# A gated cross-attention block in which the output projection is moved out of the loop over heads

## The chip, the core and the metric

The kernel runs on one core of one Trainium2 chip. The metric is the device time of one execution in microseconds. The core has a matmul engine (PE), whose weight loads are told apart in the profile as PEld, a vector engine (DVE), a scalar engine (ACT), GpSimd (POOL) and a queue engine (SP) that issues the transfers between device memory and on-chip memory. PE sums into eight PSUM banks of 128 partitions x 512 fp32 columns, and DVE and ACT read them.

## The reference

One block of a model with gated cross-attention. Cut to what is computed (the shapes are B = 2, S = 512 queries, 1024 keys, D = 1024, H = 32 heads of DH = 128):

```python
x = x + tanh(g_xattn[0]) * xattn(layernorm(x), ctx_4096, mask, bias, Wq, Wk, Wv, Wo)
x = x + tanh(g_ffn[0])   * ffn(layernorm(x), Wq', Wr, aux_keys, aux_values, Wvd, Wvu, Wu1, bu1, Wu2, ...)

def xattn(hidden_q, hidden_kv, mask, bias, Wq, Wk, Wv, Wo):
    q, k, v = (heads of) hidden_q @ Wq, hidden_kv @ Wk, hidden_kv @ Wv
    score = where(mask, einsum('bqhd,bkhd->bhqk', q, k) / sqrt(DH) + bias, -inf)
    ctx = einsum('bhqk,bkhd->bqhd', softmax(score), v)
    return ctx.reshape(b, lq, h * dh) @ Wo

def ffn(h, ...):
    query = h @ Wq'.T                                    # 64 wide
    router = (query @ Wr.T) @ (aux_keys @ Wr.T).T / sqrt(48) + log_rel
    top8 of 256 slots by router; w = softmax(query . aux_keys / 8 + log_rel over these 8)
    aux_out = (w @ aux_values) @ Wvd.T @ Wvu.T
    u = clip(0.5 * log1p(var(h)) / mean(log1p(var(h))) + 2.5 * sigmoid(gelu(h @ Wu1.T + bu1) @ Wu2.T + bu2), 0, 5)
    gate = sigmoid(gate_w1 * clip((u - 0.5) / 1.5, 0, 1) + gate_bias); gate = 0 where gate < 0.05
    return h + gate * aux_out
```

The mask keeps only the keys past the valid length, at most the last quarter of the 1024. The mean inside u runs over all 1024 tokens, so that no token's gate is known before the last token's variance is.

## The kernel before

The kernel reads the mask first and picks one of three programs by how wide the window of kept keys is. With these inputs it is the first, which the code calls `TIGHT`: 192 keys for each of the two batch elements (`KW`). The 1024 tokens are eight tiles of 128 (`T`), four to a batch element (`QT`). Every fp32 product that is to be exact is made of three passes over halves: each operand is split in a high part `HI` (rounded to fp32r, a copy on ACT, L2088) and a low part `LO` (the rest, a subtraction on DVE, `less`, L857), and PE takes high x high, high x low and low x high. So a product over 8 chunks of 128 rows is 24 matmuls.

Start: x and the windows of the context are loaded, normalised, transposed and split (`xnT_p`, `ctxT_n`). Then `run_paired` (L377) runs head 0, a hardware loop of 6 turns of 5 heads, and head 31. All engines run the same sequence of heads, each its own part, tied by semaphores. In one head, by PE's code (`head`, L1878):

- the first part: the scores of eight tiles (3 matmuls of 192 columns each, in two banks `score_half` in turn), and between them the value projection of this head (`v_mms`, 24 matmuls of 384 columns into `proj_ps[0]`) and the output projection of the head before (`out_p`, L1809: 16 groups of three matmuls of 512 columns, in `proj_ps[1]` and `head_ps` in turn). Scores for tile t wait until DVE has read tile t-2. DVE adds the bias and takes the row maximum (`score`, L1215; L1222), ACT takes the exponential and the row sum (`exp`, L2359), and DVE adds each of the 16 output groups, times 1/sum and the tanh of the gate, to the residual y (`add_p`, L1176). Among these DVE and ACT split the key and the query weights of the next head.
- the second part: V is turned, the unnormalised probabilities are turned (`turn_p`, three blocks of keys in two banks), P x V is summed for both batch elements (`pv`), and between them lie the key projection (24 matmuls of 384 columns) and the query projection (48 of 512) of the next head, as four fills of 18 matmuls.

After the last head (`rest`), the last head's output projection, a second layernorm and the feed-forward part run in two halves of four tiles, and the result is stored.

SP issues all transfers in the order of its code, each after a wait for what frees its buffer (`when`). In a head (`head` in `attend_tight`, L627) these are: the next Wk and Wq (512 KB each), bias tiles 4 and 5 (96 KB each; four slots), the next Wv, bias tiles 6 and 7, this head's Wo, and bias tiles 0 to 3 of the next head. In the last head, L597 to L608 (`load_tail`) stand after that: the 15 loads of the feed-forward part. POOL masks each bias tile when it has come (L783).

Of the kernel before, what the change touches and what calls it, by code (L numbers as in the profile page):

```python
# [32 lines left out]
ALU = mybir.AluOpType  # L33
# [9 lines left out]
P = 128  # L43
# [12 lines left out]
def program(nc, x, ctx_in, bias, mask, g_xattn, g_ffn, Wq, Wk, Wv, Wo, ffn_Wq, ffn_Wr, ffn_keys, ffn_values,  # L56
# [24 lines left out]
    TAIL = KW - P  # L81
    TK = B * KW
# [11 lines left out]
    x1_t = x1.rearrange("(t p) d -> p t d", p=P)  # L94
    x_t = x.rearrange("b (t p) d -> b p t d", p=P)
# [79 lines left out]
    mask_n = at("mask_n", part(VV, 0, 1.5), [P, T, KW], U8)  # L175
    ident = at("ident", place(0.5), [P, P])
# [63 lines left out]
    with ExitStack() as stack:  # L240
# [31 lines left out]

        def probs_tile(t):
            return probs_n[:, t % QT, t // QT * KW:(t // QT + 1) * KW]
# [78 lines left out]
        F_LOADS = {"x": QT, "small": 8, "rows": 2}  # L353
        dve_step = sem("dve_step")
# [79 lines left out]

        FILLS = [(0, 1), (2, 3), (4, 5, 6), (7, 8), (9, 10), (11, 12), (13, 14), (15, 16)]
# [19 lines left out]
        marks = {mode: {} for mode in (TIGHT, PAIRED, GENERAL)}  # L455
        INIT_STEPS = 2
# [13 lines left out]
        def _(sp):  # L470
# [142 lines left out]
            def attend_tight():  # L613
# [12 lines left out]

                def head(g, last):  # L627
                    if not last:
                        when(weight_lo["v"], g + 1)
                        load_weight("k", g + 1)  # L630
                        when(weight_lo["q"], g + 1)
                        when(weight_lo["o"], g)
                        load_weight("q", g + 1)
                    next_bias(g, 4)
# [6 lines left out]
                    if not last:  # L641
                        when(weight_lo["q"], g + 2)
                    else:
                        when(weight_lo["q"], H)
                        when(weight_lo["o"], H - 1)
                    load_weight("o", g)
                    if not last:
                        for t in range(T, T + 4):
                            next_bias(g, t)
                    else:  # L650
                        load_tail()
# [21 lines left out]
                head(H - 1, True)  # L673

# [64 lines left out]
            with sp.If(mode == TIGHT):  # L739
                follow(TIGHT)  # L740
                attend_tight()
                rest(True)
# [12 lines left out]
        def _(pool):  # L755
# [42 lines left out]

            def rest(paired):
# [11 lines left out]
            with pool.If(mode == TIGHT):  # L811
                follow(TIGHT)
                attend_tight()
                rest(True)
# [14 lines left out]
        def _(dve):  # L829
# [363 lines left out]
            def attend_tight():  # L1193
# [30 lines left out]

                def v_all(g):
                    dve.wait_ge(v_hi, g + 1)
                    less(v_n[:, LO, :, :].rearrange("p t d -> p (t d)"), turn_ps[0][:, 0:TK],
                         v_n[:, HI, :, :].rearrange("p t d -> p (t d)")).then_inc(v_lo, 1)

                def pT_tile(g, n):  # L1230
                    dve.wait_ge(pT_hi, TT * g + n + 1)
                    less(pT[:, n % 2, LO, :], turn_ps[n % 2][:, :], pT[:, n % 2, HI, :]).then_inc(pT_lo, 1)

                def head(g, first, last):
                    if not first:
                        out_p(g - 1, 1)
                    for i in range(2 * YG):
                        if i % 2 == 0:
                            score(g, i // 2)
                        if not first:  # L1240
                            add_p(g - 1, i)
                        if not last and i == 3:
                            weight("k", g + 1)
                        if not last and i == 7:
                            weight("q", g + 1)
                    v_all(g)
                    make_coef_p(g)

                    def fill(n):
                        if last:  # L1250
                            for k in FILLS_PAIRED[n]:
                                take(k)

                    fill(0)
                    pT_tile(g, 0)
                    pT_tile(g, 1)
# [3 lines left out]
                    if not last:  # L1260
                        kq(g + 1, 0)
                    pT_tile(g, 2)
                    weight("o", g)
                    fill(2)
                    if not last:
                        kq(g + 1, 1)
                    fill(3)
                    if not last:
                        kq(g + 1, 2)
                    out_p(g, 0)  # L1270
# [33 lines left out]
                run_paired(dve, head)  # L1304

# [150 lines left out]
            with dve.If(mode == TIGHT):  # L1456
                follow(TIGHT)
                attend_tight()
                rest(True)
# [12 lines left out]
        def _(pe):  # L1472
# [347 lines left out]
            def attend_tight():  # L1820
# [14 lines left out]
                def v_mms(g, ns, first=False):  # L1835
                    if ns[0] == 0:
                        pe.wait_ge(weight_lo["v"], g + 1)
                        pe.wait_ge(kq_lo, 1 if first else 3 * g + 3)
                    for n in ns:
                        mm = project(proj_ps[0], "v", ctxT_n, slice(0, TK), n)  # L1840
# [3 lines left out]
                def start_group(k):  # L1844
                    if k >= 4:
                        pe.wait_ge(start_lo, k - 3)
                    if 8 <= k < 14:
                        tile = (k - 8) // 2
# [731 lines left out]
```

## Time and profile before

| | us |
|---|---|
| median of 3 runs | 1409.5 (1404.14 to 1410.3) |
| profiled execution, its own time | 1409.61 |
| span of its trace | 1407.4 |
| mean granted PE clock | 0.981 |
| busy PE, PEld | 1335.8, 1107.5 |
| busy DVE, ACT, POOL | 912.2, 493.7, 201.6 |
| start, up to the first scores of head 0 | 67.05 |
| head 0 | 29.87 |
| heads 1 to 30 | 1145.12 |
| head 31, up to its last P x V | 36.43 |
| everything after | 128.9 |

The busy times come from the page's table of engines. The stretches are cut where PE starts the score matmuls of a head in the timeline (67.05, 96.92, 1242.04) and where it starts the output projection of the last head (1278.47); the last row is 1407.4 - 1278.47. Read first which engine is busy almost all the time and which one the chain of waits names, then how the time splits over the stretches: four fifths of it are thirty heads that are alike, so one head's timeline is worth reading row by row.

### The profile page before, as it was taken

The numbers are of one execution on the slowest core, as the hardware profiler recorded it, in microseconds if no ns is written. First come the engines' busy times: TensorE is split into PE (matmuls) and PEld (weight loads), VectorE is DVE, ScalarE is ACT, GpSimd is POOL, SyncE is SP. The second block draws the span as 40 slices with busy tenths as digits, with TensorE's granted clock in tenths as the row PEclk, the third lists the DMA queues.
The fourth block names the chain that finished last, engine by engine and source line by source line (L and its number), as shares of the span: only waits on it lengthen the run. The fifth ranks groups of instructions, "written<-read, shape, count | busy, mean of one in ns | idle before, by whom it ended". The sixth has DMA issues, their size and how long they took to land.

```text
span 1407.4 us, 21916 instructions
## 1 busy us (share of the span) xinstructions
PE 1335.8 (95%) x6755; PEld 1107.5 (79%) x6755; DVE 912.2 (65%) x1790; ACT 493.7 (35%) x1074; POOL 201.6 (14%) x280
## 2 busy tenths in 40 slices
PE   2899999999999999999999999999999999997887
PEld 2788888888888888888888887888888888874554
DVE  6656666766666566666666666666656676667754
ACT  3343333333333333333333333333333333333242
POOL 0011111111111011111111111111111111101450
PEclk9999999999999999999999999999999999998987
DMA  8132222222222222222222222222222222230003
GB/s 255 31 89 82 79 82 83 70 75 76 83 83 77 64 77 68 80 80 84 76 76 69 81 82 82 78 65 73 72 79 83 83 69 81 68 94 18 1 1 122
DMA packets 149199, 108.07 MB, mean 77 GB/s; under 512 B 9938, under 2 KB 142036, under 8 KB 148948
## 3 DMA queue, kind: packets, MB, share of 16 engines
q1 hardware_dynamic: 149076, 106.48, 25.2%
q8 instruction: 72, 1.18, 0.4%
q14 instruction: 51, 0.42, 0.1%
HBM read 102.26 MB, written 4.19 MB: 76 GB/s over the span
## 4 chain that ended last, share of the span: by engine, by line
PE 85%; DVE 9%; issue 3%; ACT 1%; DMA 1%; DVEq 0%; SPq 0%; ACTq 0%
PE proj_ps L1489 43%; PE head_ps L1480 12%; PE proj_ps L1480 12%; PE score_ps L1480 5%; PE turn_ps L1475 4%; PE head_ps L1874 4%; DVE y L1182 2%; PE out_ps L1874 2%; DVE stats L868 1%; PE proj_ps L1543 1%; DVE probs_n L1222 1%; PE turn_ps L1480 1%; PE turn_ps L1566 1%; DVE probs L1182 1%; DVE hT L857 1%
## 5 line engine op out<-in xcount | busy, mean ns | idle before, releaser
L1489 PE MATMUL proj_ps<-xnT_p,wq 128*128 128x512 f32 x1536 | 365.5, 394 | 1.6 <-DVE xnT_p L857 1.6
L1489 PEld LDWEIGHTS proj_ps<-xnT_p,wq 128*128 128x128 f32 x1536 | 286.5, 189 | 60.0 <-DVE xnT_p L857 1.8
L783 POOL TENSOR_TENSOR bias_n<-bias_n,hide_n 128x192 f32<-128x192 f32 x256 | 158.8, 627 | 1093.6 <-DMA bias_n<-in_fside_Bx32xSxS_dram 1041.0
L2363 ACT ACTIVATE probs_n<-probs_n,row 128x192 f32<-128x192 f32 x256 | 116.9, 457 | 357.8 <-DVE row L1222 352.8
L1480 PE MATMUL head_ps<-wo,oT_p 128*128 128x512 f32 x768 | 233.0, 411 | 6.2 <-DVE probs L1182 3.5
L1480 PE MATMUL proj_ps<-wo,oT_p 128*128 128x512 f32 x768 | 225.9, 402 | 0.0
L1489 PE MATMUL proj_ps<-ctxT_n,wv 128*128 128x384 f32 x768 | 195.5, 338 | 0.0
L1489 PEld LDWEIGHTS proj_ps<-ctxT_n,wv 128*128 128x128 f32 x768 | 141.6, 188 | 30.3
L857 DVE TENSOR_TENSOR pT<-turn_ps,pT 128x512 fp32r<-128x512 f32 x96 | 63.4, 688 | 148.8 <-ACT pT L2088 148.8
L1480 PEld LDWEIGHTS proj_ps<-wo,oT_p 128*128 128x128 f32 x768 | 137.1, 188 | 28.0 <-DVE y L1182 15.3
L858 DVE SCALAR_TENSOR_TENSOR qT_p<-proj_ps,qT_p 128x512 fp32r<-128x512 f32 x64 | 44.3, 692 | 173.7 <-ACT qT_p L2088 173.6
L1489 PE MATMUL proj_ps<-ctxT_n,wk 128*128 128x384 f32 x768 | 153.1, 348 | 1.7 <-DVE ctxT_n L857 1.7
L1480 PEld LDWEIGHTS head_ps<-wo,oT_p 128*128 128x128 f32 x768 | 127.3, 190 | 34.2 <-DVE y L1182 16.1
L1489 PEld LDWEIGHTS proj_ps<-ctxT_n,wk 128*128 128x128 f32 x768 | 134.5, 193 | 2.0 <-DVE ctxT_n L857 2.0
L1480 PEld LDWEIGHTS score_ps<-kT_n,qT_p 128*128 128x128 f32 x768 | 117.7, 190 | 16.8 <-DVE row L1222 8.8
L1480 PE MATMUL score_ps<-kT_n,qT_p 128*128 128x192 f32 x768 | 118.0, 270 | 8.1 <-DVE row L1222 7.7
L2088 ACT ACTIVATE pT<-turn_ps 128x512 fp32r<-128x512 f32 x96 | 54.0, 597 | 188.6 <-PE turn_ps L1475 188.6
L1182 DVE SCALAR_TENSOR_TENSOR probs<-proj_ps,row,probs 128x512 f32<-128x512 f32 x128 | 95.7, 748 | 26.4 <-PE proj_ps L1480 26.4
L1182 DVE SCALAR_TENSOR_TENSOR probs<-head_ps,row,probs 128x512 f32<-128x512 f32 x128 | 95.7, 748 | 17.5 <-PE head_ps L1480 10.2
L2088 ACT ACTIVATE qT_p<-proj_ps 128x512 fp32r<-128x512 f32 x64 | 38.3, 598 | 196.2 <-PE proj_ps L1489 196.2
L1182 DVE SCALAR_TENSOR_TENSOR y<-proj_ps,row,y 128x512 f32<-128x512 f32 x128 | 95.7, 748 | 11.0 <-PE proj_ps L1480 9.7
L1182 DVE SCALAR_TENSOR_TENSOR y<-head_ps,row,y 128x512 f32<-128x512 f32 x128 | 95.9, 749 | 5.1 <-PE head_ps L1480 0.7
(201 smaller groups left out, 1365.5 us busy)
## 6 DMA issues: line engine op xcount, KB each, us to landing
bias_n<-in_fside_Bx32xSxS_dram SPq DMA_DIRECT2D x256, 96.0 KB, 2.4
raw<-in_L_xattn_Wk_dram SPq DMA_DIRECT2D x32, 512.0 KB, 4.0
raw<-in_L_xattn_Wq_dram SPq DMA_DIRECT2D x32, 512.0 KB, 4.0
raw<-in_L_xattn_Wv_dram SPq DMA_DIRECT2D x32, 512.0 KB, 4.2
raw<-in_L_xattn_Wo_dram SPq DMA_DIRECT2D x32, 512.0 KB, 3.4
probs<-in_x_dram SPq DMA_DIRECT2D x4, 512.0 KB, 7.7
y<-in_x_dram SPq DMA_DIRECT2D x1, 2048.0 KB, 10.8
out_dram<-probs SPq DMA_DIRECT2D x4, 512.0 KB, 2.7
```

Source lines behind the costliest of these rows:

```text
L783: nc.gpsimd.tensor_tensor(bias_n[:, n % 4, :], bias_n[:, n % 4, :], hide_n[:, n, :], ALU.add).then_inc(bias_masked, 1)
L857: return V.tensor_tensor(dst, src, hi.bitcast(F32), ALU.subtract)
L858: return V.scalar_tensor_tensor(out=dst, in0=src, scalar=scale, in1=hi.bitcast(F32), op0=ALU.mult, op1=ALU.subtract)
L868: did(V.bn_stats(stats[:, t, k, :], src[:, t, k * BANK:(k + 1) * BANK]), wait=(k == 1))
L1182: V.scalar_tensor_tensor(out=y_b[:, qt, cols], in0=OUT_PAIRED[i % 2][:, :], scalar=coef_p[:, b * QT + qt:b * QT + qt + 1], in1=y_b[:, qt, ...
L1222: V.tensor_tensor_reduce(probs_tile(t), score_half[t % 2][:, 0:KW], bias_n[:, t % 4, :], -1.0, NO_SCORE, ALU.add, ALU.min, negmax_p[:, t:t ...
L1475: last = pe.transpose(dst[:, n * P:(n + 1) * P], blk, ident[:])
L1480: mm = pe.matmul(dst, a, b, start=(n == 0), stop=(n == len(pairs) - 1))
L1489: return pe.matmul(dst[:, 0:cols.stop - cols.start], w[m][:, a, c * DH:(c + 1) * DH], src[:, b, c, cols], start=(n == 0), stop=(n == 3 * N ...
L1874: mm = pe.matmul(PV_BANKS[b][:, :], v_n[rows, a, n, :], pT[rows, n % 2, h, :], start=(n == b and (a, h) == PASSES[0]), stop=(n == b + 1 an ...
L2088: return A.activation(dst, src, ACT.Copy, scale=scale)
L2363: A.activation(probs_tile(t), probs_tile(t), ACT.Exp, bias=negmax_p[:, t:t + 1], scale=-1.0, accum_out=rowsum_p[:, t:t + 1]).then_inc(exp_ ...
```

## The change

Only the program for the narrow window changes.

- In the heads the output projection is gone. DVE now divides the probabilities by their sum before they are turned (`share_p`, one batch element at a time: maximum, reciprocal, a multiplication of 128 x 4 x 192). The three blocks of turned probabilities have three banks of their own. The value projection goes to another bank, and the key and query projection of the next head are three fills of 24 matmuls. Each head's output, split in halves, is stored to device memory (`store_oT`, two transfers of 256 KB) by SP, after this head's bias loads.
- In the last head SP issues the feed-forward loads, four Wo blocks and four head outputs ahead of bias tiles 4 to 7; ACT and DVE split the first three Wo blocks among the scores.
- After the heads, `rest_tight` makes three sweeps over the 32 heads, for tiles 0 to 3, tiles 4 and 5, and tiles 6 and 7. Each keeps its sum in 8, 4 and 4 PSUM banks over all heads (24, 12 and 12 matmuls a head); x, with the gate, is added once at its end (`add_acc`). Per head of a sweep SP loads Wo (512 KB) and the head's output (512 KB in the first sweep, 256 KB in the others), four slots each, and ACT and DVE split Wo three heads ahead.
- The feed-forward part of tiles 0 to 3 is woven into the second sweep and that of tiles 4 and 5 into the third, by tables of the head's number, on PE, DVE and ACT. That of tiles 6 and 7, the gate of all tiles, and the 16 additions of the memory's output come after the last sweep.

The diff, cut to its core:

```diff
@@ SP, head @@
-                    load_weight("o", g)
+                def store_oT(g, b):
+                    when(oT_lo, 2 * g + b + 1)
+                    sp.dma_start(oT_dram[...], oT_n[:, b, :, :, :]...).then_inc(oT_out, DMA)
...
+                    if not last:
+                        when(weight_lo["v"], g + 1)
+                        load_weight("k", g + 1)
+                        when(weight_lo["q"], g + 1)
+                        load_weight("q", g + 1)
+                    else:
+                        load_ffn()
+                        for k in range(4):
+                            load_wo(k)
+                        when(oT_out, 2 * DMA * (H - 1))
+                        for k in range(4):
+                            load_oT(k)
+                    next_bias(g, 4)
...
+                    for b in range(B):
+                        store_oT(g, b)
@@ SP, rest_tight @@
+                sp.dma_start(xs0[:, :, :], x_t[0]).then_inc(f_load["x"], DMA)
+                for k in range(4, SWEEPS * H):
+                    when(wo_lo, k - 3)
+                    load_wo(k)
...
+                    when(*swept(k - 4))
+                    load_oT(k)
@@ DVE, head @@
-                    for i in range(2 * YG):
-                        if i % 2 == 0:
-                            score(g, i // 2)
-                        if not first:
-                            add_p(g - 1, i)
...
+                    for t in range(T):
+                        score(g, t)
+                        if not last and t == 1:
+                            weight("k", g + 1)
+                        if not last and t == 3:
+                            weight("q", g + 1)
+                        if last and t in (2, 4, 6):
+                            split_wo(t // 2 - 1)
+                        if t == 5:
+                            share_p(g, 0)
+                    share_p(g, 1)
@@ PE, head @@
-                    for i in range(2 * YG):
-                        if not first and i < 12:
-                            v_mms(g, range(2 * i, 2 * i + 2))
-                        if i % 2 == 0 and 2 <= i < 2 * T - 2:
-                            scores(i // 2 + 1)
-                        if not first:
-                            out_p(g - 1, i)
+                    for t in range(T):
+                        scores(g, t, first)
+                        v_mms(g, range(3 * t, 3 * t + 3))
...
+                    fill(0)
+                    turn_v(g)
+                    for n in range(TT):
+                        turn_p(g, n)
+                    fill(1)
+                    for n in range(TT):
+                        pv(g, n, first)
+                    fill(2)
@@ PE, rest_tight @@
+                def sweep_head(k):
+                    sweep, h = k // H, k % H
+                    pe.wait_ge(oT_load[k % 4], DMA * (k // 4 + 1))
+                    pe.wait_ge(wo_lo, k + 1)
+                    for j in range(2 * len(SWEEP_TILES[sweep])):
...
+                        for i, (a, b) in enumerate(PASSES):
+                            mm = pe.matmul(ACC_ALL[j][:, :], oT_in[:, k % 4, t // 2, a, ...],
+                                           wo[k % 3][:, b, n * BANK:(n + 1) * BANK], start=(h == 0 and i == 0), stop=...)
...
+                for k in range(SWEEPS * H):
+                    sweep_head(k)
+                    if sweep == 1:
+                        if h in (1, 3):
+                            router_n(h // 2)
...
+                        if 6 <= h < 14:
+                            turn_n(H_AT[0] + h - 6)
+                        if 15 <= h < 23:
+                            units_n(0, 0, h - 15)
...
```

What the tables do to the order is seen in the instructions themselves. On PE, at the first part of the last head, this stands before: scores, values and the projection of the head before in turn.

```order
L1480 MATMUL score_ps<-kT_n,qT_p 128x192 x6
L1489 MATMUL proj_ps<-ctxT_n,wv 128x384 x2
L1480 MATMUL head_ps<-wo,oT_p_77 128x512 x3
L1489 MATMUL proj_ps<-ctxT_n,wv 128x384 x2
L1480 MATMUL proj_ps<-wo,oT_p_77 128x512 x3
L1489 MATMUL proj_ps<-ctxT_n,wv 128x384 x2
L1480 MATMUL score_ps<-kT_n,qT_p 128x192 x3
```

And this at the same place after (lines are those of the changed kernel); `wu_in` is a feed-forward weight that is turned as a fill of the last head:

```order
L1772 MATMUL score_ps<-kT_n,qT_p 128x192 x3
L1781 MATMUL turn_ps<-ctxT_n,wv 128x384 x3
L1772 MATMUL score_ps<-kT_n,qT_p 128x192 x3
L1781 MATMUL turn_ps<-ctxT_n,wv 128x384 x3
L2240 MATMUL proj_ps<-ident,wu_in 128x128 x16
L1767 MATMUL score_ps<-ident,vT 128x128 x3
```

The pair of the first two rows stands eight times in the last head, in heads 0 to 30 too; the rows here begin with the last two of them. Between two groups of scores there are now three matmuls instead of ten. On DVE, from the first score tile of the last head, this stands before:

```order
L1222 ISA probs_n,row<-score_ps,bias_n 128x192
L1222 ISA row 128x1
L1182 SCALAR_TENSOR_TENSOR probs<-head_ps,row,probs 128x512
L1182 SCALAR_TENSOR_TENSOR probs<-proj_ps,row,probs 128x512
L1222 ISA probs_n,row<-score_ps,bias_n 128x192
```

And this in the last head after, from the end of score tile 2 (in the other heads the next head's Wq, of the same size, is split behind score tile 3):

```order
L1352 ISA row 128x1
L987 TENSOR_TENSOR wo_n_95<-wo_in,wo_n_95 128x1024
L1352 ISA probs_n,row<-score_ps,bias_n 128x192
L1352 ISA row 128x1
L1352 ISA probs_n,row<-score_ps,bias_n 128x192
L1352 ISA row 128x1
L987 TENSOR_TENSOR wo_n_96<-wo_in,wo_n_96 128x1024
L1352 ISA probs_n,row<-score_ps,bias_n 128x192
L1352 ISA row 128x1
L1359 TENSOR_SCALAR row<-row 128x4
L1361 RECIPROCAL row<-row 128x4
L1364 TENSOR_TENSOR probs_n<-probs_n,row 128x4x192
```

The additions to the residual are gone; the division by the sum of the first batch element's tiles stands between score tiles 5 and 6. On SP, at the start of the last head, this stands before:

```order
L619 DMA bias_n<-in_fside_Bx32xSxS_0_dram 128x192
L619 ISA
L619 DMA bias_n<-in_fside_Bx32xSxS_0_dram 128x192
L487 DMA raw<-in_L_xattn_Wo_dram 128x1024
L597 DMA wu_in<-in_L_ffn_Wu_dram 128x2048
```

And after:

```order
L773 DMA wvd_in<-in_L_ffn_Wvd_dram 64x1024
L774 DMA wvu_in<-in_L_ffn_Wvu_dram 128x8x64
L777 DMA slots<-in_L_ffn_log_rel_dram 1x256 x2
L750 DMA wo_in<-in_L_xattn_Wo_dram 128x1024 x4
L755 DMA oT_in<-oT_dram 128x2x512 x4
L687 ISA
L687 DMA bias_n<-in_fside_Bx32xSxS_0_dram 128x192
```

The bias tiles of the last head, which stood ahead of the feed-forward loads, now stand behind them and behind 4 MiB of Wo blocks and head outputs.

## Rows read from the trace of the kernel before

**Rows 1.** The page: busy time of each engine, and the chain that ended last.

```profile
PE 1335.8 (95%) x6755; PEld 1107.5 (79%) x6755; DVE 912.2 (65%) x1790; ACT 493.7 (35%) x1074; POOL 201.6 (14%) x280
...
PE 85%; DVE 9%; issue 3%; ACT 1%; DMA 1%; DVEq 0%; SPq 0%; ACTq 0%
```

**Rows 2.** Groups: line, engine, out<-in, count | busy us, mean ns | idle before.

```profile
L1480 PE MATMUL head_ps<-wo,oT_p 128*128 128x512 f32 x768 | 233.0, 411 | 6.2 <-DVE probs L1182 3.5
L1480 PE MATMUL proj_ps<-wo,oT_p 128*128 128x512 f32 x768 | 225.9, 402 | 0.0
...
L1182 DVE SCALAR_TENSOR_TENSOR y<-head_ps,row,y 128x512 f32<-128x512 f32 x128 | 95.9, 749 | 5.1 <-PE head_ps L1480 0.7
```

**Rows 3.** Timeline of PE in one head: start us, us, engine, line, instruction.

```profile
592.98 0.81 PE L1480 MATMUL score_ps<-kT_n,qT_p 128*128 128x192 f32 x6
593.62 0.53 PE L1489 MATMUL proj_ps<-ctxT_n,wv 128*128 128x384 f32 x2
...
602.39 0.86 PE L1480 MATMUL proj_ps<-wo,oT_p 128*128 128x512 f32 x3
603.09 0.51 PE L1489 MATMUL proj_ps<-ctxT_n,wv 128*128 128x384 f32 x2
...
611.62 0.49 PE L1475 MATMUL turn_ps<-ident,vT 128*128 128x128 f32 x3
611.87 3.37 PE L1489 MATMUL proj_ps<-ctxT_n,wk 128*128 128x384 f32 x18
...
620.82 8.46 PE L1489 MATMUL proj_ps<-xnT_p,wq 128*128 128x512 f32 x36
...
630.90 0.81 PE L1480 MATMUL score_ps<-kT_n,qT_p 128*128 128x192 f32 x6
```

**Rows 4.** Windows: from:to us; PE, PEld, DVE, ACT, POOL busy; PEclk, DMA share, GB/s.

```profile
96.92:1242.04 1145.12, 1138.84 (x5851) 960.82 (x5850) 747.29 (x1441) 405.51 (x900) 149.86 (x240) 1.00 0.26 76
1242.04:1278.47 36.43, 31.72 (x183) 24.89 (x182) 24.93 (x50) 16.33 (x38) 2.21 (x4) 0.95 0.39 107
606.00:608.00 2.00, 2.00 (x12) 1.74 (x11) 1.78 (x5) 0.96 (x4) 0.24 (x1) 1.00 0.80 250
22.00:24.00 2.00, 0.43 (x2) 0.43 (x3) 1.86 (x6) 0.00 (x0) 0.00 (x0) 1.00 1.03 412
```

**Rows 5.** Timeline of head 0, PE, ACT and DVE; in brackets idle before and releaser.

```profile
67.05 0.81 PE L1480 MATMUL score_ps<-kT_n,qT_p 128*128 128x192 f32 x6
...
68.81 1.28 ACT L2363 ACT_TABLE_LOAD   x1
...
72.50 1.23 DVE L857 TENSOR_TENSOR wq<-raw,wq 128x1024 fp32r<-128x1024 f32 x1 [1.70 <-ACT wq L2088]
...
74.06 1.59 PE L1480 MATMUL score_ps<-kT_n,qT_p 128*128 128x192 f32 x6 [2.50 <-DVE row L1222]
```

**Rows 6.** Transfers by issue: count, KB each, median us from issue to landing.

```profile
bias_n<-in_fside_Bx32xSxS_dram SPq DMA_DIRECT2D x256, 96.0 KB, 2.4
...
wvu_in<-in_L_ffn_Wvu_dram SPq DMA_DIRECT2D x1, 256.0 KB, 8.9
```

**Rows 7.** Timelines of SP's issues and of POOL, head 0 and last head.

```profile
70.34 0.39 SPq L487 DMA_DIRECT2D raw<-in_L_xattn_Wv_dram  x1
70.98 0.99 SPq L619 DMA_DIRECT2D bias_n<-in_fside_Bx32xSxS_dram  x2
...
75.54 1.06 POOL L783 TENSOR_TENSOR bias_n<-bias_n,hide_n 128x192 f32<-128x192 f32 x2 [3.00 <-DMA bias_n<-in_fside_Bx32xSxS_dram]
...
1256.50 0.34 SPq L597 DMA_DIRECT2D wu_in<-in_L_ffn_Wu_dram  x1
...
1262.57 0.59 SPq L608 DMA_DIRECT2D wvu_in<-in_L_ffn_Wvu_dram  x1
```

**Rows 8.** Timeline of PE's weight loads for the last products of the memory.

```profile
1397.44 0.93 PEld L1480 LDWEIGHTS turn_ps<-wvuT,mixT 64*128 64x128 f32 x3 [0.35 <-DVE y L983]
1398.72 0.93 PEld L1480 LDWEIGHTS turn_ps<-wvuT,mixT 64*128 64x128 f32 x3 [0.35 <-DVE y L983]
```

More of the change, by code:

```diff
@@ L353, in program @@
         F_LOADS = {"x": QT, "small": 8, "rows": 2}
+        norm_done = sem("norm_done")
+        oT_out = sem("oT_out")
+        oT_load = [sem(f"oT_load{i}") for i in range(4)]
+        wo_load = [sem(f"wo_load{i}") for i in range(4)]
+        wo_hi = sem("wo_hi")
+        wo_lo = sem("wo_lo")
+        sweep_ps = sem("sweep_ps")
+        acc_ps = sem("acc_ps")
+        acc_sb = sem("acc_sb")
         dve_step = sem("dve_step")
@@ L455, in program @@
         marks = {mode: {} for mode in (TIGHT, PAIRED, GENERAL)}
+        n_mark = {n: i + 1 for i, n in enumerate(("std0", "rk", "router", "slots", "values", "query0", "std1", "query1",
+                                                  "std2", "query2", "logvar", "sig", "gate"))}
         INIT_STEPS = 2
@@ L741, in _ @@
                 attend_tight()
-                rest(True)
+                rest_tight()
             with sp.Else():
@@ L1867, in pv, with scores @@
-                def pv(g, n):
+                def scores(g, t, first):
+                    if t % QT == 0:
+                        pe.wait_ge(kq_lo, 3 * g + 2 + t // QT)
+                    if t == 0 and first:
+                        pe.wait_ge(start_lo, 22)
+                    if t >= 2:
+                        pe.wait_ge(score_sb, T * g + t - 1)
+                    b = t // QT
+                    split_product(score_half[t % 2][:, 0:KW], lambda a, c: qT_p[:, a, t * P:(t + 1) * P],
+                                  lambda h, c: kT_n[:, h, b * KW:(b + 1) * KW]).then_inc(score_done, 1)
@@ new lines, in turn_v, with pv @@
+                def turn_v(g):
+                    pe.wait_ge(vT_sb, g + 1)
+                    pe.wait_ge(score_sb, T * g + T - 1)
+                    turn_blocks(V_TURNED, [vT[:, k * P:(k + 1) * P] for k in range(TT)]).then_inc(v_turned, 1)
+                def turn_p(g, n):
+                    if n < 2:
+                        pe.wait_ge(norm_done, B * g + n + 1)
+                    turn_blocks(P_BANKS[n], [probs_block(n, qt) for qt in range(QT)]).then_inc(p_turned, 1)
+                def pv(g, n, first):
@@ L2064, in _ @@
                 attend_tight()
-                rest(True)
+                rest_tight()
             with pe.Else():
@@ L2389, in head @@
                             weight("q", g + 1, (kq_ps, 3 * g + 3))
-                        if t == 5 and not first:
-                            vT_all(g)
-                    v_all(g)
+                        if last and t in (1, 3, 5):
+                            split_wo(t // 2)
+                    vT_all(g)
                     def fill(n):
                         if last:
-                            for k in FILLS_PAIRED[n]:
-                                take(k)
+                            for k in FILLS_N[n]:
+                                take_n(k)
                     fill(0)
-                    pT_tile(g, 0)
-                    pT_tile(g, 1)
+                    if not last:
+                        kq(g + 1, 0)
+                    v_all(g)
+                    for n in range(TT):
+                        pT_tile(g, n)
                     if not last:
```

697 lines of the change are left out of this document (598 added, 99 removed).

## The prediction, made before the changed kernel ran

> **What bounds the kernel now.** Read the page first [rows 1]: the matmul engine (PE) is busy 95% of the span, VectorE (DVE) 65%, and 85% of the chain that ended last is PE. Then ask what PE's time is made of, and take start-to-start distances, not busy means. The groups by line [rows 2] put the output projection at 233.0 + 225.9 us for 1536 matmuls of 512 columns, 0.299 us each. But the busy time of a group depends on how its overlap with its neighbours is booked. The timeline of one head [rows 3] gives the real distance: 36 query matmuls span 8.46 us, less 0.39 for the last one's latency, over 35 steps = **0.2305 us** per 512 columns; 18 key matmuls of 384 columns give (3.37 - 0.35)/17 = 0.178; six score matmuls of 192 columns take 0.64 (592.98 to 593.62), 0.107 each. A group of three of the projection takes 0.70 to the start of what follows (602.39 to 603.09), and 3 x 0.2305 = 0.69: the projection costs 0.2305, as any other.
>
> So a head is 18.64 us of scores, values and projection of the head before (592.98 to 611.62) and 19.28 of the rest (611.62 to 630.90), 37.92; over heads 1 to 30 the mean is 1145.12/30 = 38.17 [rows 4], 0.25 more for the loop's turns. In the first part PE's own work is 24 x (0.178 + 0.107) + 48 x 0.2305 = 17.90: PE waits 0.74 us a head. DVE's 16 additions of 0.75 us [rows 2] cost the path that and no more.
>
> **Heads 1 to 30.** Out of each go 48 matmuls, 16 additions, one weight split; in come two normalisations of the probabilities (each a 128x768 multiply, by the 1.23 us of 1024 columns in [rows 5] about 0.9, and two small steps) and two stores of 256 KB. PE's floor in the first part falls to 24 x 0.285 = 6.84 us. But that part has a second path, which 11 us of projection covered: scores in, exponentials, the split of the query weight on ScalarE, then on DVE, then score tile 4 on DVE, which frees the bank for tile 6 on PE. Head 0 of the trace has no projection beside its scores, and DVE's order there is the new one: PE starts tile 6 at 74.06, 7.01 after tile 0, having waited 2.50 us; DVE had waited 1.70 for ScalarE's wq. A table load of 1.28 that only head 0 has explains 0.4 of it [rows 5]. So tile 6 starts at 6.6, and two steps of scores and three value matmuls (2 x 0.85) close the part at **8.35**. Bounds: 6.84 if the path hides again, 9.0 if the next key weight lands late (its load now stands behind the two stores on SP, and lands by my sum 0.9 us after the head starts). I take 8.35, since it is the measured order. The normalisation of the second half ends 12.1 after the start, PE needs it at 13.1 (after 24 key matmuls): hidden, with 1 us to spare. The rest stays at 19.28: same matmuls in another order. A head: 8.35 + 19.28 + 0.25 = 27.88; 30 x (38.17 - 27.88) = **-308.7**.
>
> **Start and head 0.** The first value projection (24 matmuls) leaves the start. What PE waits for there next, DVE's xn_stage, doesn't move. Head 0 took 96.92 - 67.05 = 29.87 us without a projection, and I book it as unchanged. 0, at most 2 either way.
>
> **Last head.** Here SP's order changes most. Before, bias tiles 4 to 7 are issued as scores come out, and the feed-forward inputs after them. Now 15 small and large loads, four Wo (2 MiB) and four oT (2 MiB) are issued first. The feed-forward inputs took from 1256.50 to 1262.57 + 8.9 = 15.0 us [rows 6, 7]. Four MiB more, at 250/0.80 = 312 GB/s (the window in which one Wo block moves [rows 4]), take 13.4. Does a small load wait for those ahead of it? POOL's addition of bias tile 6 starts 4.5 us after its issue (70.98 to 75.54) where a Wv load stands ahead, against a median landing of 2.4 [rows 6, 7]: yes. Bias tile 4 lands about 28.7 us into the head; then POOL 0.6, four scores, two splits of Wo (1.2 each) and one normalisation on DVE: PE can go on at 34.8 instead of 8.35. The second part took 1278.47 - 1260.54 = 17.9 (from the turning of V in the same timeline), 1.3 of it waits for the data that now are long in; I take 16.6. Sum 51.4 against 36.43 [rows 4]: **+15.0**. Bounds: 27 (the bias overtakes everything) to 56. On the trace's row the Trainium skill agrees: "DMA: Bandwidth & Descriptors", section "Queues, rings and completion order", says that each engine consumes the descriptors of a ring in order. By its section "Anatomy of one DMA" (2.0 us and 436 GB/s), the 7.2 MB would be in after 18.4 us, not 28.7, and the sum below 10 us less, 1444; the window at 312 GB/s decides for me.
>
> **Sweeps.** 32 x 24 + 64 x 12 = 1536 matmuls of 512 columns at 0.2305 = **354.0**. Nothing is saved on PE by summing in PSUM: before, 31 of 32 heads' share ran inside the heads. Beside them per head: one split on ScalarE (about 1) and DVE (1.23 [rows 5]) under 5.53 or 2.77 us of PE, hidden. Traffic: 1 MiB per 5.53 us in the first sweep; in the others 768 KB per 2.77 us, at 312 GB/s 2.52: hidden by a tenth. With 5 us for waits at 96 beginnings of heads.
>
> **Feed-forward in sweeps 2 and 3.** PE is full there, so each of its matmuls costs its own time. Four tiles in sweep 2: 24 + 48 matmuls at 0.2305, 16.6; by the same matmuls in the timeline after the heads: values 3.68, scores of slots 3.75, learned part 1.84, mix 1.93, routers 1.7, eight turns of h 4.2, turns of prob 1.0: 34.8. Two tiles in sweep 3: 72 matmuls of 256 columns, between 0.107 and 0.178, say 0.125 (9.0), and 6.7 for the rest: 15.7. One stall: the router's second product waits on ScalarE behind the square root of the statistics of tile 3, which DVE reaches after four splits and four statistics of 1.5: 4.7. Together **60.2** with the 5 above.
>
> **Tail.** After the last sweep, from the durations of the same instructions in that timeline: sums and statistics of tiles 6 and 7 and the reciprocal root 6.1, normalise, four turns with their splits to 11.9; query at low clock 4.5, units and slots 8.0 (24.4); gate and exponentials to 31.7; 16 additions with their matmuls, 4 x 0.67 and 12 x 1.0 (between DVE's 0.75 and the 1.28 that such a group takes at the end of the trace [rows 8]): 46.4; last store 6.2. **53**, from 47 to 60. Before, all from the last head's pv on took 1407.4 - 1278.47 = 128.9. The feed-forward part and the last projection thus go from 128.9 to 354.0 + 60.2 + 53 = 467.2: **+338.3**.
>
> **Sum**, against the profiled execution, 1409.6 us (span 1407.4 and 2.2 around it; median of the runs 1409.5): 1409.6 - 308.7 + 15.0 + 338.3 = **1454 us**.
>
> **Rivals.** (a) *PE keeps its pace in the scores* (not slower): if tile 6 never waits, that is if DVE's score tile 4 ends before 5.1 us into the head instead of 6.6, the part is 6.84, each head 1.5 less: 1454 - 45 = 1409. For: DVE's work there sums to 6 us, under PE's 6.84. Against: head 0, where it is latency in a row over three engines. (b) *The projection really costs 0.299*, as the groups say: 1536 x 0.0685 = 105 less, 1349. Against: 0.70 us for a group of three. (c) *The small loads overtake*: no jam, last head 27: 1430. Against: bias behind Wv. (d) *The sweeps are bound by transfers*: at 250 GB/s, 3.15 us for 768 KB; of 64 heads some 35 have no or little feed-forward work and lose 0.38 each, 13; with stalls of the four-deep buffers after the 2 MiB load of x up to 30: 1475. For: 312 GB/s leaves a tenth. Against: the window at 22 us moved 412 GB/s [rows 4]. (e) *The change doesn't do what it says*, PE's sums being elsewhere than in the sweeps: the order of instructions excludes it.
>
> **How the numbers follow.** Forecast 0.56 (its own range 1440 to 1468), (a) 0.08, (b) 0.02, (c) 0.12, (d) 0.17, others 0.05. From (c) to (d) is 0.85: range 1426 to 1482. A measurement can tell about 0.5%, 7 us. Faster by more: (b), a share of (a): 0.06; within: the rest of (a) and some of the others, 0.07; slower 0.87.
>
> **What would show it.** Score matmuls of successive heads 27.9 apart, with a PE wait of about 1.2 before tile 6 on DVE's row; a hole in PE of some 25 us in the last head, POOL waiting for bias; 5.5 us per head in the first sweep, about 2.8 in the bare heads of the others; 50 to 55 us after the last of them. Heads under 27 make (a) right; no hole, (c); bare heads over 3 us, (d). I am wrong most likely where several engines take turns, the last head and the tail.

## The result, and the profile after

The changed kernel took 1508.1 us (median of 4 runs, 1500.49 to 1509.21) against 1409.9: the ratio is 1.069, with a 95% interval of 1.065 to 1.073. The direction was forecast, the size was not: 1454 us, at most 1482. The profiled execution is the shortest of the four, 1500.49 us with a span of 1498.3; the sums below are made against it. From the page of the changed kernel, engines and chain, to be held against [rows 1]:

```profile
PE 1337.8 (89%) x6831; PEld 1130.1 (75%) x6831; DVE 702.3 (47%) x1450; ACT 551.0 (37%) x1146; POOL 192.5 (13%) x280
...
PE 67%; DMA 10%; issue 7%; DVE 7%; ACT 6%; SPq 2%; DVEq 1%; ACTq 0%
...
oT_dram<-oT_n SPq DMA_DIRECT2D x64, 512.0 KB, 3.2
...
raw<-in_L_xattn_Wk_dram SPq DMA_DIRECT2D x32, 512.0 KB, 5.4
```

PE is busy for as long as before (1337.8 us, 1335.8 then) in a span 91 us longer. DVE lost 210 us of work, which bought nothing, as it was not what the kernel waited for. A tenth of the chain is transfers now, nearly all of it the key weight: its load takes 5.4 us to land. The stretches, as in [rows 4] (head 0; heads 1 to 30; last head; first sweep; second and third sweep; tail):

```profile
64.67:92.73 28.06, 26.62 (x149) 23.06 (x147) 14.40 (x34) 13.15 (x30) 4.69 (x8) 1.00 0.31 90
92.73:985.46 892.73, 813.98 (x4412) 702.96 (x4410) 428.51 (x1020) 360.42 (x870) 138.50 (x240) 0.98 0.41 115
985.46:1035.01 49.55, 25.65 (x136) 20.99 (x134) 16.38 (x37) 18.11 (x40) 3.15 (x4) 0.66 0.52 164
1035.01:1209.10 174.09, 174.09 (x771) 144.20 (x769) 42.61 (x39) 33.75 (x35) 0.00 (x0) 1.00 0.57 201
1209.10:1442.10 233.00, 226.69 (x1054) 182.01 (x1052) 128.08 (x163) 93.79 (x117) 32.30 (x12) 0.99 0.62 213
1442.10:1498.30 56.20, 39.09 (x159) 30.25 (x158) 28.45 (x67) 11.85 (x23) 10.42 (x4) 0.67 0.20 77
```

| stretch | before | forecast | measured |
|---|---|---|---|
| start | 67.05 | 67.05 | 64.67 |
| head 0 | 29.87 | 29.87 | 28.06 |
| heads 1 to 30 | 1145.12 | 836.4 | 892.73 |
| last head | 36.43 | 51.4 | 49.55 |
| all after it | 128.9 | 467.2 | 463.3 |

One row is off, by 56.3 us; the other four together by 10 us the other way. A head took 892.73/30 = 29.76 us instead of 27.88. So read one of them. The timeline of PE in an ordinary head of the changed kernel, which answers to [rows 3]; in brackets the idle time before and who ended it:

```profile
329.39 0.48 PE L1772 MATMUL score_ps<-kT_n,qT_p 128*128 128x192 f32 x3
...
334.44 0.58 PE L1772 MATMUL score_ps<-kT_n,qT_p 128*128 128x192 f32 x3 [1.22 <-DVE row L1352]
...
337.51 0.58 PE L1772 MATMUL score_ps<-kT_n,qT_p 128*128 128x192 f32 x3 [1.09 <-DVE row L1352]
...
339.33 4.32 PE L1781 MATMUL proj_ps<-ctxT_n,wk 128*128 128x384 f32 x24
...
358.51 0.48 PE L1772 MATMUL score_ps<-kT_n,qT_p 128*128 128x192 f32 x3
```

The second part is 358.51 - 339.33 = 19.18 us (19.28 forecast). The first is 9.94 instead of 8.35, with **two** waits, before score tiles 4 and 6, where head 0 has only the one before tile 6. What stands behind the first, in the timelines of SP and of ScalarE there:

```profile
324.89 1.22 SPq L697 DMA_DIRECT2D oT_dram<-oT_n  x2
326.36 0.40 SPq L555 DMA_DIRECT2D raw<-in_L_xattn_Wk_dram  x1
...
331.79 1.06 ACT L2566 ACTIVATE wk<-raw 128x1024 fp32r<-128x1024 f32 x1 [1.60 <-DMA raw<-in_L_xattn_Wk_dram]
```

The key weight is issued after the stores of the head before, which must wait for that head's end, and lands 331.79 - 329.39 = 2.4 us into the head. DVE's split of it stands ahead of score tile 2, whose bank tile 4 of PE needs.

Every fifth head, the first of a turn of the loop, took 32.8 us on average instead of 29.15. The timeline of DVE at such a place in the changed kernel:

```profile
388.61 0.69 DVE L988 SCALAR_TENSOR_TENSOR qT_p<-proj_ps,qT_p 128x512 fp32r<-128x512 f32 x1 [4.76 <-ACT qT_p L2566]
393.42 0.36 DVE L1352 CUSTOM_DVE_ANT_0 probs_n<-score_ps,bias_n 128x192 f32<-128x192 f32 x1 [4.12 <-issue]
```

and in the kernel before:

```profile
289.71 0.69 DVE L857 TENSOR_TENSOR oT_p<-out_ps,oT_p 128x512 fp32r<-128x512 f32 x1 [2.57 <-issue]
```

"issue" is idle time for which no semaphore accounts. It was there before, with ten matmuls between two groups of scores to cover a part of it; now three matmuls stand there, and the idle time itself is longer, 4.1 to 4.2 us at the five turns where it was 2.3 to 2.6. In each of them one packet of code is fetched. The queue of that code in the window from 389.3 to 393.4, which lies in the idle time above (packets, MB, share):

```profile
q14 instruction: 1, 0.01, 0.6%
```

And the wait has a tail. The window of this head's first part:

```profile
387.78:401.61 13.83, 9.65 (x49) 9.33 (x48) 6.83 (x18) 5.72 (x15) 2.35 (x4) 0.75 0.53 148
```

It is 3.9 us longer than the ordinary one, but PE's wait in it is 4.2 us against 2.3, 1.9 more. The rest is the clock: 0.75 on average here and 1.00 in the ordinary heads.

### The profile page after: what moved, and what is told of

The parts are those of the page before. It is cut to its first block, busy times and chain, and to the rows that moved or that the text cites. A ratio compares the mean times of both kernels' runs of the same rounds, so it can differ in the third digit from the quotient of the medians.

```text
span 1498.3 us, 21482 instructions
## 1 busy us (share of the span) xinstructions
PE 1337.8 (89%) x6831; PEld 1130.1 (75%) x6831; DVE 702.3 (47%) x1450; ACT 551.0 (37%) x1146; POOL 192.5 (13%) x280
## 4 chain that ended last, share of the span: by engine, by line
PE 67%; DMA 10%; issue 7%; DVE 7%; ACT 6%; SPq 2%; DVEq 1%; ACTq 0%
PE proj_ps L1781 23%; DMA raw<-in_L_xattn_Wk_dram 9%; PE turn_ps L2262 9%; PE score_ps L2262 8%; PE head_ps L2180 3%; PE turn_ps L1781 3%; PE score_ps L1772 3%; PE proj_ps L2262 3%; PE turn_ps L1767 2%; PE out_ps L2180 2%; PE score_ps L1767 2%; ACT wk L2566 2%; ACT wq L2566 2%; PE out_ps L2262 1%; PE head_ps L2262 1%
## 5 line engine op out<-in xcount | busy, mean ns | idle before, releaser
L987 DVE TENSOR_TENSOR wo_n<-wo_in,wo_n 128x1024 fp32r<-128x1024 f32 x96 | 126.4, 1318 | 244.1 <-ACT wo_n L2566 243.9
L2566 ACT ACTIVATE wo_n<-wo_in 128x1024 fp32r<-128x1024 f32 x96 | 101.7, 1059 | 278.3 <-PE out_ps L2262 140.5
L1781 PE MATMUL turn_ps<-ctxT_n,wv 128*128 128x384 f32 x768 | 189.6, 357 | 0.0
L2262 PE MATMUL turn_ps<-wo_n,oT_in 128*128 128x512 f32 x576 | 150.3, 396 | 0.0
L2262 PE MATMUL score_ps<-wo_n,oT_in 128*128 128x512 f32 x576 | 147.7, 392 | 0.0
L1781 PEld LDWEIGHTS turn_ps<-ctxT_n,wv 128*128 128x128 f32 x768 | 128.9, 200 | 0.0
L2262 PEld LDWEIGHTS score_ps<-wo_n,oT_in 128*128 128x128 f32 x576 | 109.0, 189 | 23.2
L2262 PEld LDWEIGHTS turn_ps<-wo_n,oT_in 128*128 128x128 f32 x576 | 107.2, 190 | 24.0 <-issue 2.4
L1352 DVE CUSTOM_DVE_ANT_0 probs_n<-score_ps,bias_n 128x192 f32<-128x192 f32 x256 | 84.4, 353 | 58.2 <-issue 28.7
L1364 DVE TENSOR_TENSOR probs_n<-probs_n,row 128x768 f32<-128x768 f32 x64 | 62.1, 971 | 2.2
```

Source lines behind the costliest of these rows:

```text
L987: return V.tensor_tensor(dst, src, hi.bitcast(F32), ALU.subtract)
L1352: V.tensor_tensor_reduce(probs_tile(t), score_half[t % 2][:, 0:KW], bias_n[:, t % 4, :], -1.0, NO_SCORE, ALU.add, ALU.min, negmax_p[:, t:t ...
L1364: V.tensor_tensor(p_b, p_b, recip_p[:, own].unsqueeze(2).to_broadcast((P, QT, KW)), ALU.mult).then_inc(norm_done, 1)
L1781: return pe.matmul(dst[:, 0:cols.stop - cols.start], w[m][:, a, c * DH:(c + 1) * DH], src[:, b, c, cols], start=(n == 0), stop=(n == 3 * N ...
L2262: mm = pe.matmul(ACC_ALL[j][:, :], oT_in[:, k % 4, t // 2, a, t % 2 * P:(t % 2 + 1) * P], wo[k % 3][:, b, n * BANK:(n + 1) * BANK], start= ...
L2566: return A.activation(dst, src, ACT.Copy, scale=scale)
```

## The experiments

A head's time below is the distance of the first score matmuls of successive heads, mean over heads 1 to 30. Theory L says that the key weight comes late, since it is queued behind the stores; theory D that the first part is a latency path over DVE, whatever is loaded. The times saved are differences of medians. Those of the changed kernel are against 1508.1, and its profiled execution was 7.6 us under that, so what an edit gave is read more surely from the heads of the two traces: 30 heads took 892.7 us in the changed kernel.

**Stores behind the weight loads.** SP's part of a head:

```diff
                         load_weight("q", g + 1)
+                        if not first:
+                            for b in range(B):
+                                store_oT(g - 1, b)
...
-                    for b in range(B):
-                        store_oT(g, b)
+                    if last:
+                        for b in range(B):
+                            store_oT(g, b)
```

> The changed kernel, with the two stores of a head's output issued behind the next-but-one head's key and query loads instead of ahead of them. Theory L (the key weight comes late, because its load stands behind the stores on SP: in the changed kernel ScalarE waits 1.60 us for it at each head's start): the wait of about 1.2 us before score tile 4 is gone, the first part falls from 9.95 us to about 8.8 as in head 0, a head from 29.15 to about 28.0, the kernel by some 34 us. Theory D (the first part is bound only by the order of splits and score tiles on VectorE): a head stays at 29.15. At the loop's turns: if the 3.6 us extra come from code that is fetched beside the stores and weight loads, they fall to 2.5; if not they stay.

Measured 1462.3 us, 45.8 less (ratio to the kernel before 1.038, 1.035 to 1.042). A head takes 28.43 on average (the 30 of them 852.9, 39.8 less) and 27.6 to 28.0 between turns. The key weight is now issued ten microseconds before the head that splits it, and the wait before tile 4 is gone. SP, ScalarE and PE in the head that starts at 180.96:

```profile
170.98 0.38 SPq L555 DMA_DIRECT2D raw<-in_L_xattn_Wk_dram  x1
...
176.45 1.21 SPq L697 DMA_DIRECT2D oT_dram<-oT_n  x2
...
181.65 1.05 ACT L2572 ACTIVATE wk<-raw 128x1024 fp32r<-128x1024 f32 x1
...
187.56 0.58 PE L1778 MATMUL score_ps<-kT_n,qT_p 128*128 128x192 f32 x3 [1.05 <-DVE row L1358]
```

The bytes are the same, only their place in the queue differs. Theory L holds for the wait before tile 4. A first part is 8.42 to 8.8 us now, close to the forecast's 8.35. At the turns the forecast of this edit was half right. VectorE idles less, 2.6 to 2.9 us where it was 4.1 to 4.2:

```profile
382.58 0.36 DVE L1358 CUSTOM_DVE_ANT_0 probs_n<-score_ps,bias_n 128x192 f32<-128x192 f32 x1 [2.58 <-issue]
```

But the five heads there still take 3.4 us more than the others (31.3 against 27.9), a part of it at a lower clock (0.73 in the first part of the one at 520.80, 1.00 in the one at 208.57).

**Query split behind the scores.** On ScalarE and DVE:

```diff
-                        if not last and t == 3:
-                            weight("q", g + 1)
...
                     share_p(g, 1)
+                    if not last:
+                        weight("q", g + 1)
```

> The changed kernel, with the split of the query weight moved on ScalarE and VectorE from behind score tile 2 or 3 to behind all scores. Theory D: the wait of 1.08 us before score tile 6 is gone, the one before tile 4 (1.2 us) stays, the first part is about 8.8 us, a head 28.1, the kernel 32 us faster. Theory L alone: the wait only moves, since the late key weight sets the end: a head stays within 0.3 of 29.15.

1474.2 us (1.047, 1.044 to 1.049), 34.0 less. The 30 heads took 864.2, 28.5 less. Between turns a head takes 27.8 to 28.3 (28.7 once), and the wait before tile 4 is all that is left of the two between turns, here in the head that starts at 150.62:

```profile
155.61 0.58 PE L1772 MATMUL score_ps<-kT_n,qT_p 128*128 128x192 f32 x3 [1.16 <-DVE row L1352]
```

Theory D holds for the wait before tile 6. Each theory explains one wait, and neither both.

**Both.**

> Both edits together. If the first part is the sum of two independent waits (1.2 and 1.08 us), it falls from 9.95 us to about 7.3, near the matmul engine's own 6.84, a head to 26.7, the kernel from 1508 to about 1430. If a third path stands behind them (the normalisation, the turning of the probabilities, bias tiles), a head stays over 27.5.

1428.3 us (1.013, 1.011 to 1.015): 79.9 less than the changed kernel, where the two alone gave 45.8 and 34.0. The 30 heads took 823.1, 69.7 less, where the two alone gave 39.8 and 28.5. So the waits add up. The first part is 7.1 to 7.2 us and a head 26.8 between turns. A small price is left: the second part has grown from 19.2 to 19.6 us, and in some heads PE now waits in it for the query weight's split. PE's waits between 92 and 915 us (us in total, times, longest); the five of the first row are at the turns:

```profile
PE score_ps L1778 <- DVE row L1358: 13.5, 5, 2.9
PE proj_ps L1787 <- DVE wq L993: 3.5, 13, 0.4
```

**Ten heads a turn.**

```diff
-HEADS_PER_TURN = 5
+HEADS_PER_TURN = 10
```

> The changed kernel with the loop over heads 1 to 30 as 3 turns of 10 heads, not 6 of 5. In the changed kernel 5 heads, each the first behind a turn, take 32.8 us instead of 29.15. Theory T (each jump back stalls VectorE about 4 us while its code is fetched): 2 such heads instead of 5, the kernel 11 us faster. Rival (the stall grows with the body's length): no gain.

1500.0 us in two runs. That is 8.1 under the changed kernel's median, but its ratio to the kernel before, 1.065 (1.063 to 1.067), overlaps the changed kernel's, the profiled executions are level (1499.57 and 1500.49), and the heads take 29.78 on average, 29.76 before the edit. Theory T's mechanism, a stall at each jump back, is there: VectorE's idle time by "issue" before score tiles fell from the first row (changed kernel) to the second (us in total, times, longest); the longest is the last head's.

```profile
DVE probs_n L1352 <- issue: 28.7, 7, 7.7
```

```profile
DVE probs_n L1352 <- issue: 13.5, 3, 7.8
```

But the heads gained no time by it. Some within a turn are slower instead: 30.1, 31.9, 30.0 and 32.4 us among the first ten, ahead of the first jump. In the head that starts at 180.67 the key weight lands half a microsecond later still, and PE's clock falls behind the waits (the value matmuls take 1.22 us where they took 0.71):

```profile
183.52 1.06 ACT L2566 ACTIVATE wk<-raw 128x1024 fp32r<-128x1024 f32 x1 [2.06 <-DMA raw<-in_L_xattn_Wk_dram]
...
187.47 1.22 PE L1781 MATMUL turn_ps<-ctxT_n,wv 128*128 128x384 f32 x3
```

The rival's "no gain" holds for the heads, its mechanism (a longer stall) not: the stalls at the two turns are 2.7 and 3.0 us, not over 4. Why the key weight lands later there was not tried; more code is fetched beside it (below).

**Two heads a turn**, on top of both edits.

> a_both with the loop over heads 1 to 30 as 15 turns of 2 heads. With 10 heads a turn the changed kernel gained nothing and fetched more code (133 packets of instructions against 77). Theory T (each jump costs 2.8 to 4 us): 15 stalls for 5, the kernel 25 to 40 us slower than a_both. Rival F (code that still lies in the engine's buffer is not fetched again, and two heads fit): no stall, the heads 27.4 down to 26.8 on average, the kernel 18 us faster.

1418.3 us (1.005, 1.003 to 1.007), 10.0 less, and the heads 26.89 on average instead of 27.44, which is 16.3 us. (The start of this profiled execution was 3.0 us longer; the start varied from 64.5 to 69.7 us over the changed kernel and its edits.) The stall is gone from DVE, although there are 15 turns; at the start of one:

```profile
150.40 0.36 DVE L1358 CUSTOM_DVE_ANT_0 probs_n<-score_ps,bias_n 128x192 f32<-128x192 f32 x1 [0.16 <-issue]
```

The pages' queues say what differs (packets, MB, share). The changed kernel, five heads a turn:

```profile
q8 instruction: 28, 0.46, 0.1%
q14 instruction: 49, 0.40, 0.1%
```

Ten heads a turn:

```profile
q8 instruction: 61, 1.00, 0.3%
q14 instruction: 72, 0.59, 0.1%
```

Two heads a turn:

```profile
q8 instruction: 24, 0.39, 0.1%
q14 instruction: 21, 0.17, 0.0%
```

77, 133 and 45 packets of code. A program with fewer heads in its loop is also shorter, so these sums alone prove nothing. The windows of heads 1 to 30 do: the first row is the changed kernel (92.73 to 985.46), the second the one with two heads a turn (95.36 to 902.07).

```profile
q14 instruction: 33, 0.27, 0.1%
```

```profile
q14 instruction: 3, 0.02, 0.0%
```

Rival F holds: a short body isn't fetched again at each turn. And the fetch can be tied to the wait. Each of DVE's five idle times at a turn of the changed kernel has one packet of this queue in it, 1.7 to 1.9 us after DVE's last work, and DVE goes on 2.4 to 2.5 us after the packet began. With the stores moved (a_stores) the packet comes 0.4 to 0.6 us after the last work, and the idle time is about 1.5 us shorter. That stores and weight loads on their way delay the fetch is inferred from this one edit.

**The last head: Wo splits moved behind the scores**, with the bias tiles where the change put them, on top of both edits (ScalarE likewise):

```diff
-                        if last and t in (2, 4, 6):
-                            split_wo(t // 2 - 1)
...
+                    if last:
+                        for k in range(3):
+                            split_wo(k)
                     out_n(g, 0)
```

> a_both with the three Wo splits of the last head moved from between its scores to behind them (ahead of the output's split); the bias tiles stay behind the feed-forward, Wo and head-output loads. In a_both PE waits 13.99 us before tile 4 and 6.14 before tile 5 or 6, and the last head takes 48.75 us. Theory J (bias 4 to 7 are queued behind 6.8 MiB): the second wait's end, some 27 us into the head, stays, PE has one long wait instead of two, the last head shrinks by 3 us at most. Rival W (the Wo blocks, which land late, hold VectorE between the scores): both waits go and the head falls by some 20 us.

1434.3 us in its one run, against 1428.3 with both edits: no gain. The last head took 966.20 - 918.52 = 47.7 instead of 48.8, with one wait in place of two; its end hardly moved:

```profile
933.20 4.73 SPq L687 DMA_DIRECT2D bias_n<-in_fside_Bx32xSxS_dram  x4
...
945.84 0.96 PE L1779 MATMUL score_ps<-kT_n,qT_p 128*128 128x192 f32 x3 [21.76 <-DVE row L1358]
```

**... and the bias tiles issued first.** The loads of the Wo blocks and of the head outputs move with `load_ffn`:

```diff
                     else:
...
-                        load_ffn()
...
                     next_bias(g, 7)
+                    if last:
+                        load_ffn()
...
```

> a_both with the Wo splits behind the scores as in c_wolate, and with bias tiles 4 to 7 of the last head issued ahead of the feed-forward, Wo and head-output loads. Theory J: no wait of PE among the last head's scores, the first part is 7.2 us, the last head falls from 48.75 to between 27 and 32 (some feed-forward weights may then be late for their turns), the kernel from 1428 to about 1410, level with the kernel before. Rival W: no more than c_wolate gives.

1411.2 us (1.001, 0.998 to 1.003): 17.0 less than with both edits, the same as the kernel before. No wait is left among the scores. One of 4.01 follows for the first feed-forward weight, and the last head is 945.36 - 916.24 = 29.1 us:

```profile
927.51 1.94 PE L2248 MATMUL proj_ps<-ident,wu_in 128*128 128x128 f32 x8 [4.01 <-DMA wu_in<-in_L_ffn_Wu_dram]
...
945.36 1.20 PE L2270 MATMUL turn_ps<-wo_n,oT_in 128*128 128x512 f32 x2
```

Theory J holds: the bias behind the big loads was the bound, and the wait for the first Wo block stood under its cover. What the Wo splits would cost among the scores with the bias tiles early was not run.

**All of it, and the kernel before with two heads a turn.**

> c_last (stores behind the weight loads, query split behind the scores, last head's bias tiles ahead, Wo splits behind the scores) with 15 turns of 2 heads. If the turns' stalls and the last head are independent, 1411.2 less the 16 us that heads 1 to 30 lose to turns in c_last (27.42 against 26.89 a head) gives 1395, some 1% under the kernel before. Rival (the stall is merely covered elsewhere, as a first read of the last head's code): within 4 us of c_last.

> The kernel before with 15 turns of 2 heads. In its trace VectorE idles 2.3 to 2.6 us at each of 5 jumps, and a head is 0.25 us longer on average than between them: if short loops spare that, 5 to 8 us less, 1402 to 1405. If the cover of the projection's matmuls hides the jump, as the prediction took it, no change within 4 us.

With everything: 1396.6 us, ratio to the kernel before 0.992 (0.990 to 0.994). The kernel before with the loop's constant alone: 1403.7, ratio 0.996 (0.995 to 0.998), its heads 37.93 instead of 38.17 on average. So the ten matmuls had not covered the whole stall. Of the 13.1 us under the kernel before, 6.0 need nothing of this change. What moving the projection gives, with its mistakes of order mended, is the rest: about 7 us, half a per cent.

## Why the prediction was wrong

**What bounds it, and the price of the projection**: right. 0.2305 us for 512 columns was the price; in the sweeps, 24 matmuls of a head take 5.44 us (0.2267 each), here at the end of the first sweep and in bare heads of the third:

```profile
1205.13 1.52 PE L2262 MATMUL score_ps<-wo_n,oT_in 128*128 128x512 f32 x6
1206.49 1.52 PE L2262 MATMUL proj_ps<-wo_n,oT_in 128*128 128x512 f32 x6
...
1435.20 1.52 PE L2262 MATMUL score_ps<-wo_n,oT_in 128*128 128x512 f32 x6
1436.56 1.52 PE L2262 MATMUL turn_ps<-wo_n,oT_in 128*128 128x512 f32 x6
```

1.36 us for six, with no wait: 1536 of them are 348 us, 354 forecast. Rivals (b) and (d) fall by these rows.

**Heads 1 to 30**: this step failed. "The part at 8.35" was right in mechanism for one of two waits. The other I had in hand, as a late key weight behind the stores, but mis-sized it three times over. I took the stores as 256 KB each, in the description and in the sum; they are 512 KB, 1 MiB a head. I let the key weight land 0.9 us into the head; it lands at 2.4. And I set its bound at 9.0, as if one wait would hide in the other, while they stand on different score tiles and add up: 9.94. The edit of the stores alone gives nearly the forecast's head (27.86 on average between turns, against 27.63 without the turn's share). That is 1.52 us of each of 30 heads, 46 us.

**The loop's turn**, the term 0.25 a head: mis-sized too. It was the price under cover. The cover was what the change removed, by the prediction's own words on another path, and the stall was to be read in the trace before, in the stretch of heads 1 to 30, as five waits of DVE of 2.3 to 2.6 us. They grew to 4.1 and more, and the price of a turn became 3.6 us, for the five of them 10.6 us more than booked. With the 46 this is the whole 56.3.

**Start and head 0**: booked at nothing, gained 4.2, beyond the 2 allowed. 2.4 of it is the start, within what it varied by from one execution to another; head 0 took 28.0 to 28.1 in three traces with this order of work.

**Last head**: right, 49.55 for 51.4 with its bounds from 27 to 56. POOL masks the first late bias tile 26.2 us in, where 28.7 was the landing forecast. The first row below is SP's issue of the bias tiles, the second ScalarE's split of the first Wo block, the last POOL's masking:

```profile
1000.12 5.04 SPq L687 DMA_DIRECT2D bias_n<-in_fside_Bx32xSxS_dram  x4
...
1002.02 1.06 ACT L2566 ACTIVATE wo_n<-wo_in 128x1024 fp32r<-128x1024 f32 x1 [13.74 <-DMA wo_in<-in_L_xattn_Wo_dram]
...
1011.64 3.15 POOL L904 TENSOR_TENSOR bias_n<-bias_n,hide_n 128x192 f32<-128x192 f32 x4 [41.12 <-DMA bias_n<-in_fside_Bx32xSxS_dram]
```

The 18.4 us that the forecast worked out from "Anatomy of one DMA" in "DMA: Bandwidth & Descriptors" of the Trainium skill is further off; its terms are a fit for transfers that GpSimd issues, and SP issues these. Two things make up the 26.2: for 14.7 us (985.46 to 1000.12) SP was still issuing what stands ahead, and for 11.5 more the tiles were on their way, where the median landing of such a tile is 2.2. Only the second can be the order within the ring, and it is in line with the section "Queues, rings and completion order" there. c_last takes both away at once: the same loads in another order, 18.6 us less in the last head (47.7 in c_wolate, 29.1). Rival (c) falls. Not foreseen was that PE would have two waits: 14.5 us, to 1004.66, for the first Wo block, and 6.1, to 1012.78, for the bias tiles. The first was nearly hidden under the second: without it the last head was 1.1 us shorter (c_wolate).

**Feed-forward and tail**: right. From 1035.01 to the last sweep's end at 1442.10 are 407.1 us, less 348.2 for the sweeps 58.9 (60.2 forecast), the router's wait among them at 4.5 (4.7). The tail took 56.2 for 53. The last 12 groups of the memory cost 1.28 each, the upper of the two bounds, where I took 1.0:

```profile
1225.56 1.11 PE L1772 MATMUL head_ps<-rkT,wr_in 48*64 48x256 f32 x2 [4.50 <-ACT rkT L2566]
...
1483.48 2.76 PE L1772 MATMUL turn_ps<-wvuT,mixT 64*128 64x512 f32 x6
1486.05 2.76 PE L1772 MATMUL score_ps<-wvuT,mixT 64*128 64x512 f32 x6
```

Rival (a), that PE keeps its pace, came nearly true only after two edits: 7.13 us with both against its 6.84.

The range left out the case that happened. It ran from (c) to (d), neither of which slows the heads, and the heads' own upper bound was 9.0 for the first part, 30 times 0.65 us or 19.5 in all. Two unknown waits of a repeated part should have been added before multiplying by 30.

## What to carry to other kernels

Work that an engine does between two waits is also their cover. Before taking it out, list every wait under it, each with its own place, and add those on different places. A transfer that must wait for a head's end should not stand ahead of one that the next head starts with, nor a small load that is needed now behind megabytes that are needed later. Summing in PSUM instead of adding on VectorE gains nothing where the matmul engine is the bound.

## What the hardware showed that I had not expected

The length of a loop's body has a price by itself. The kernel before fetched 123 packets of code with five heads a turn and, with two, those of the rows below. Short turns took 10.0 us from the changed kernel with both edits, 14.6 from it with the last head mended too (c_last to d_all), and 6.0 from the kernel before, although there are 15 turns for 6.

```profile
q8 instruction: 13, 0.21, 0.1%
q14 instruction: 17, 0.14, 0.0%
```

The Trainium skill, "Runtime: NRT & Kernel Launch", section "Instruction fetch mechanics", says that a taken branch whose target is not in the engine's current window of two pages (of 256 instructions each) forces a fetch before execution goes on. The traces agree that the jump back forces one when the body is long: a turn of two heads is 126 instructions of VectorE in the trace, waits and register operations included, and its idle time at the turn shown above is 0.16 us; a turn of five is 306, and there it is 4.12, with a packet of code in it. How large the window is, two lengths do not settle.

A long wait of PE is paid twice. Its granted clock was 0.66 on average in the changed kernel's last head, in which it stood idle for 14.5 and 6.1 us, and 0.75 in the first part of a turn's first head, against 1.00 in the ordinary ones, whose two waits of 1.1 to 1.2 us cost no clock.
